# Channel sums of several jobs in succession, in free z banks, with a new job order and more adds by DMA

**Profiler page.** The page is one execution under the profiler, slowest core; times in us unless marked ns, Lnnn a source line. Parts: engine busy times, 40 slices in busy tenths (PEclk is TensorE's granted clock), DMA queues, the critical chain, the costliest instruction groups (busy, mean ns, idle before and its releaser), DMA issues.

```text
span 111.3 us, 2057 instructions; the slowest of 8 cores (110.6 to 111.3 us)
## 1 busy us (share of the span) xinstructions
PE 99.4 (89%) x554; PEld 58.6 (53%) x554; DVE 97.0 (87%) x228; ACT 74.1 (67%) x195; POOL 67.4 (61%) x144
## 2 busy tenths in 40 slices
PE   4997976989999999999999999999999999967900
PEld 3756442634447455455475656754745755734500
DVE  2056798998899998999979999999999999999990
ACT  4005959999899998896983997987269377430000
POOL 5000608409367999269588787999707694899000
PEclk9999999999999999999999999999999999999997
DMA  2999999999995096999349949399594564989846
GB/s 60 223 243 315 324 333 326 346 306 355 349 318 232 11 187 129 188 270 371 129 82 187 237 166 187 132 399 263 151 253 79 212 127 103 404 159 331 331 189 263
DMA packets 6553, 25.81 MB, mean 232 GB/s; under 512 B 784, under 2 KB 784, under 8 KB 6544
## 3 DMA queue, kind: packets, MB, share of 16 engines
q1 hardware_dynamic: 5040, 19.79, 50.3%
q0 software_dynamic: 1504, 5.91, 27.9%
HBM read 10.36 MB, written 9.44 MB: 178 GB/s over the span
## 4 chain that ended last, share of the span: by engine, by line
PE 43%; DVE 25%; issue 12%; POOL 11%; ACT 5%; DVEq 1%; ACTq 0%; POOLq 0%
PE z_ps L428 25%; DVE z_ps L536 12%; POOL s_wide L367 11%; PE rows_ps L412 11%; DVE x_sb L544 6%; PE z_ps L435 6%; ACT s_rows L340 2%; DVE y_sb L536 2%; PE stat_ps L403 2%; ACT s_rows L312 1%; ACT act_junk L320 1%; DVE beta L517 1%; DVEq L168 1%; DVE var L489 1%; DVE inv_var L492 1%
## 5 line engine op out<-in xcount | busy, mean ns | idle before, releaser
L367 POOL PARTITION_BROADCAST s_wide<-s_rows x128 | 60.1, 590 | 33.2 <-ACT s_rows L340 29.0
L428 PE MATMUL z_ps<-x_sb,wt 128*128 128x288 f32 x256 | 73.2, 423 | 2.1 <-DVE x_sb L544 1.9
L428 PEld LDWEIGHTS z_ps<-x_sb,wt 128*128 128x128 f32 x256 | 45.1, 189 | 25.6 <-issue 9.3
L320 ACT ACTIVATE act_junk<-x_sb 128x1152 bf16<-128x1152 f32 x31 | 35.7, 1154 | 2.5 <-DVE x_sb L544 2.4
L536 DVE SCALAR_TENSOR_TENSOR z_ps<-z_ps,beta,s_wide 128x576 f32<-128x576 f32 x44 | 35.6, 816 | 1.5 <-POOL s_wide L367 1.0
L544 DVE TENSOR_TENSOR x_sb<-z_ps,x_sb 128x576 f32<-128x576 f32 x44 | 32.5, 750 | 0.4
L412 PE MATMUL rows_ps<-x_sb,summing 128*32 128x288 f32 x256 | 22.2, 418 | 1.5 <-ACT s_rows L312 1.1
L312 ACT ACTIVATE s_rows<-rows_ps 128x288 f32<-128x288 f32 x32 | 12.8, 401 | 11.7 <-PE rows_ps L412 11.0
L340 ACT ACTIVATE s_rows<-s_rows,s_bias,inv_var 128x288 f32<-128x288 f32 x32 | 19.1, 618 | 1.8 <-DVE s_bias L495 1.8
L536 DVE SCALAR_TENSOR_TENSOR y_sb<-z_ps,beta,s_wide 128x576 f32<-128x576 f32 x20 | 15.9, 809 | 0.9 <-PE z_ps L428 0.8
L412 PEld LDWEIGHTS rows_ps<-x_sb,summing 128*32 128x32 f32 x256 | 5.1, 107 | 13.9 <-issue 9.9
(11 more groups left out here) (27 smaller groups left out, 26.0 us busy)
## 6 DMA issues: line engine op xcount, KB each, us to landing
x_sb<-x SPq DMA_DIRECT2D x16, 576.0 KB, 16.7
out<-x_sb SPq DMA_DIRECT2D x15, 576.0 KB, 3.1
x_sb<-y_sb POOLq DMA_DIRECT2D x10, 576.0 KB, 5.3
w_in<-w SPq DMA_DIRECT2D x2, 448.0 KB, 9.2
out<-x_sb SPq DMA_DIRECT2D x2, 288.0 KB, 2.3
b_in<-b POOLq DMA_DIRECT2D x2, 3.5 KB, 8.1
```

The lines of the kernel that those rows point to most:

```text
L320: nc.scalar.activation(act_junk[:, n % 2], x_sb[:, jobs[p][1]], ACT.Square, accum_out=x_sums[:, 1, column:column + 1]).then_inc(squared, 1)
L367: nc.gpsimd.partition_broadcast(s_wide[:, p % S_RING, ROW * j:ROW * (j + 1)], s_rows[row, p % ROW_RING], channels=C).then_inc(s_spread, 1)
L428: mm = nc.tensor.matmul(z_of(p, a)[:, k], wt[:, layer], unit_of(x_sb[:, g], a)[:, k], start=True, stop=True)
```

**Starting point.**

| | before |
|---|---|
| median (2 runs) | 113.89 us (113.88 to 113.91) |
| profiled execution, its own time | 113.24 us |
| its span, slowest core | 111.3 us (cores 110.6 to 111.3) |
| PE busy | 99.4 us (89%) |
| DVE busy | 97.0 us (87%) |
| ACT busy | 74.1 us (67%) |
| POOL busy | 67.4 us (61%) |
| DMA, share of 16 engines, queue q1 and q0 | 50.3% and 27.9% |

**Task.**

```python
def _gn(v, G=32, eps=1e-5):
    B_, H_, W_, C_ = v.shape
    g = v.reshape(B_, H_, W_, G, C_ // G)
    m = jnp.mean(g, axis=(1, 2, 4), keepdims=True)
    s = jnp.var(g, axis=(1, 2, 4), keepdims=True)
    return ((g - m) / jnp.sqrt(s + eps)).reshape(v.shape)

def conv(x, kernel_w, kernel_b):               # the parts that reach the result
    kern = jnp.einsum('bchw,fc->bfhw', x, kernel_w) + kernel_b[None, :, None, None]
    kern = kern.reshape(B, O, K, H, W)
    return jnp.einsum('bchw,bokhw->bohw', x, kern)   # sum_c x_c * sum_k kern_ok

x = x + conv(_gn(x), w0, b0)
x = x + conv(_gn(x), w1, b1)
```

**Modification.**

- 17 of the 32 jobs put their row sums into a bank of a z unit that is not in use, not into `rows_ps`. The sums then wait for that unit to be free, and the products that use the unit next wait until ScalarE has copied the sums out.
- With that, the channel sums of several jobs stand behind one another in TensorE's list (places that differ only in their decimals); 15 sums follow another job's directly that way.
- Two more jobs are added by DMA: both of layer 0, groups 10 and 11 (slots 15 and 16). In all there are 12 such jobs in the lists shown, before 10.
- `S_RING` goes from 3 to 4 and `Y_RING` from 4 to 5; the second layer's weights are loaded behind group 4 and no longer behind group 2; the sum of their rows is taken at a place of its own.
- The order of jobs, the sizes of the chains and all places are new.

```diff
@@ -31,51 +31,53 @@
 
 
 
-ORDER = "00010110000011010110100010111111"
-CHAIN_SIZES = (1, 2, 2, 3, 3, 3, 2, 5, 3, 3, 2, 3)
-ADDED_BY = ("vvvvvvvvvvvvvvvv", "ddddddvdddvdvvvv")
+ORDER = "00010001101000100110011010111111"
+CHAIN_SIZES = (1, 2, 2, 3, 3, 4, 2, 4, 3, 3, 2, 3)
+ADDED_BY = ("vvvvvvvvvvddvvvv", "dddddddvddvdvvvv")
 SQUARE0_ON_DVE = (0,)
 
...
-
-S_PLACES = (-0.98, 1.02, 2.02, 4.02, 4.06, 6.02, 7.02, 8.02, 9.02, 10.02, 11.02, 14.02, 15.02, 17.02, 18.02, 19.02,
-    20.02, 21.02, 23.04, 24.02, 25.02, 29.02, 30.02, 33.02, 35.02, 40.02, 42.02, 45.02, 46.02, 47.02, 52.02, 53.02)
...
-W_PE_PLACES = {('warm up', 0): -0.99, ('rows', 0): 0.02}
...
+
+S_PLACES = (-0.98, 1.02, 2.02, 2.06, 2.08, 4.04, 5.02, 5.04, 10.02, 10.04, 12.02, 15.02, 15.04, 15.06, 19.02, 19.04,
+    19.06, 23.02, 26.02, 26.04, 27.02, 32.02, 32.04, 32.06, 41.02, 41.04, 41.06, 46.02, 46.04, 52.02, 53.02, 53.04)
...
+W_PE_PLACES = {('warm up', 0): -0.99, ('rows', 0): 0.02, ('rows', 1): 4.02}
+ROWS_IN_Z = {2: (3, 0), 3: (4, 0), 6: (6, 0), 8: (11, 0), 11: (17, 0), 12: (17, 1), 15: (20, 0), 16: (21, 0), 18:
+    (27, 0), 21: (33, 1), 22: (34, 0), 23: (34, 1), 25: (42, 0), 27: (47, 0), 28: (48, 0), 30: (54, 0), 31: (55, 0)}
 
...
 OTHER_DVE_PLACES = {('square', 0): -0.98, ('taps', 0): -0.96, ('biases', 0): -0.92, ('rows', 0): -0.84, ('biases',
-    1): 1.62, ('taps', 1): 1.7}
-LATE_ADDS = {(8, 0): 17.02, (8, 1): 18.02, (16, 0): 33.02, (22, 0): 45.02, (23, 0): 47.04, (26, 0): 53.02, (28, 0):
-    57.04, (29, 0): 59.02, (29, 1): 60.02, (30, 1): 62.02, (31, 0): 63.02}
-RESIDUAL_PLACES = {5: 31.02, 6: 39.02, 3: 40.02, 12: 57.02, 13: 60.02, 15: 70.02, 18: 81.02, 20: 95.02, 24: 103.02,
-    27: 115.02}
-
-STORE_ORDER = (2, 0, 1, 3, 6, 5, 4, 7, 8, 9, 10, 12, 11, 13, 14)
+    1): 1.02, ('taps', 1): 1.72, ('rows', 1): 2.02}
+LATE_ADDS = {(2, 0): 5.08, (5, 0): 11.02, (5, 1): 12.02, (6, 1): 14.02, (11, 0): 23.02, (12, 1): 26.06, (20, 0):
+    41.04, (25, 0): 51.02, (29, 0): 59.02, (29, 1): 60.02, (30, 1): 62.02, (31, 0): 63.02}
+RESIDUAL_PLACES = {3: 19.02, 8: 39.02, 7: 41.02, 10: 58.02, 14: 65.02, 15: 70.02, 16: 73.02, 17: 82.02, 18: 83.02,
+    22: 100.02, 24: 106.02, 27: 116.02}
+
+STORE_ORDER = (0, 2, 1, 3, 4, 5, 7, 6, 8, 9, 10, 12, 11, 13, 14)
 
 WARM_UP = (14,)
 X_AHEAD_OF_W = 1
-W1_AFTER = 2
+W1_AFTER = 4
 
 ROW_RING = 12
-S_RING = 3
-Y_RING = 4
+S_RING = 4
+Y_RING = 5
 Z_RING = 3
 
 ROW_AT = 48
@@ -279,6 +281,13 @@
         def z_of(p, a):
             return z_ps[:, (UNITS * p + a) % Z_RING, :, 0:Z_COLS]
 
+        def rows_of(p):
+
+            if p in ROWS_IN_Z:
+                unit, bank = ROWS_IN_Z[p]
+                return z_ps[:, unit % Z_RING, bank, 0:ROW]
+            return rows_ps[:, 0:ROW]
+
         block = ctx.enter_context(nc.Block())
 
         @block.sync
@@ -309,7 +318,7 @@
                 column = plan.column[layer, g]
                 act.wait_ge(rows_summed, p + 1)
                 wait(act, s_spread, ROWS * (p + 1 - ROW_RING))
-                nc.scalar.activation(s_rows[:, p % ROW_RING], rows_ps[:, 0:ROW], ACT.Copy,
+                nc.scalar.activation(s_rows[:, p % ROW_RING], rows_of(p), ACT.Copy,
                                      accum_out=x_sums[:, 0, column:column + 1]).then_inc(rows_kept, 1)
 
             def square(p):
@@ -385,13 +394,15 @@
         def _(pe):
             def sum_rows(l):
                 pe.wait_ge(wt_ready[l], 1)
+                if l == 1:
+                    wait(pe, step_done, len(STEPS) * plan.first_of_1)
                 nc.tensor.matmul(row_ps[l], wt[:, l], one_col[:], start=True, stop=True).then_inc(row_summed, 1)
 
             def add_channels(n):
 
                 wait(pe, step_done, len(STEPS) * n)
                 if n == plan.first_of_1:
-                    sum_rows(1)
+                    pe.wait_ge(row_ready[1], 1)
                 of, at = span(n)
                 for job in jobs[of]:
                     p = slot[job]
@@ -403,25 +414,35 @@
                 nc.tensor.matmul(stat_ps[:, 0:2 * at.stop].rearrange("p (j g) -> p j g", j=2), averaging[:],
                                  x_sums[:, :, of], start=True, stop=True).then_inc(stat_ready, 1)
 
-            def channel_sums(p):
-
-                if p > 0:
-                    wait_rows_kept(pe, p - 1)
-                wait_x(pe, p)
-                for j in range(ROWS):
-                    mm = nc.tensor.matmul(rows_ps[QUADRANT * j:QUADRANT * (j + 1), 0:ROW], summing[:],
-                                          x_sb[:, jobs[p][1], ROW * j:ROW * (j + 1)], start=True, stop=True)
-                mm.then_inc(rows_summed, 1)
-
-            def products(p, a):
-                layer, g = jobs[p]
-                before = UNITS * p + a - Z_RING
+            def wait_z_free(unit):
+
+                before = unit - Z_RING
                 if before == -1:
                     pe.wait_ge(row_ready[0], 1)
                 elif before >= 0 and added_by(before // UNITS) != "v":
                     pe.wait_ge(y_ready, before + 1)
                 elif before >= 0:
                     pe.wait_ge(added, added_count(before // UNITS, before % UNITS))
+
+            def channel_sums(p):
+
+                last = max((q for q in range(p) if q not in ROWS_IN_Z), default=None)
+                if p in ROWS_IN_Z:
+                    wait_z_free(ROWS_IN_Z[p][0])
+                elif last is not None:
+                    wait_rows_kept(pe, last)
+                wait_x(pe, p)
+                for j in range(ROWS):
+                    mm = nc.tensor.matmul(rows_of(p)[QUADRANT * j:QUADRANT * (j + 1)], summing[:],
+                                          x_sb[:, jobs[p][1], ROW * j:ROW * (j + 1)], start=True, stop=True)
+                mm.then_inc(rows_summed, 1)
+
+            def products(p, a):
+                layer, g = jobs[p]
+                wait_z_free(UNITS * p + a)
+                for q, (unit, _) in ROWS_IN_Z.items():
+                    if unit == UNITS * p + a:
+                        wait_rows_kept(pe, q)
                 wait_x(pe, p)
                 pe.wait_ge(wt_ready[layer], 1)
                 for k in range(Z_BANKS):
@@ -480,8 +501,6 @@
 
                 if name == "variance":
                     dve.wait_ge(mean_squared, n + 1)
-                    if n == plan.first_of_1:
-                        keep_rows(1)
                     op = nc.vector.scalar_tensor_tensor(out=step_ps("var", at), in0=mean_sq, scalar=EPS,
                                                         in1=squared_mean[:, of], op0=ALU.add, op1=ALU.subtract)
                 if name == "guarded variance":
```

More of the change, by code:

```diff
@@ L29 @@
 LAYERS = 2
-ORDER = "00010110000011010110100010111111"
-CHAIN_SIZES = (1, 2, 2, 3, 3, 3, 2, 5, 3, 3, 2, 3)
-ADDED_BY = ("vvvvvvvvvvvvvvvv", "ddddddvdddvdvvvv")
+ORDER = "00010001101000100110011010111111"
+CHAIN_SIZES = (1, 2, 2, 3, 3, 4, 2, 4, 3, 3, 2, 3)
+ADDED_BY = ("vvvvvvvvvvddvvvv", "dddddddvddvdvvvv")
 SQUARE0_ON_DVE = (0,)
-ROWS_PLACES = (-0.98, 0.04, 0.08, 2.02, 2.06, 2.16, 3.04, 4.04, 4.08, 5.02, 5.06, 7.1, 9.04, 9.08, 10.06, 10.1,
-    10.14, 13.02, 13.06, 13.1, 14.06, 15.04, 16.04, 17.06, 20.06, 23.02, 23.06, 23.12, 23.16, 26.06, 27.04, 27.08)
@@ L48 @@
-STAT_PLACES = (-0.96, 2.04, 5.02, 9.04, 12.02, 18.04, 23.02, 28.02, 34.02, 43.02, 48.02, 54.02)
-W_PE_PLACES = {('warm up', 0): -0.99, ('rows', 0): 0.02}
-STEP_PLACES = ((-0.94, -0.9, -0.88, -0.86, -0.82, -0.78, -0.76, -0.74),
[11 rows of a table removed]
-OTHER_DVE_PLACES = {('square', 0): -0.98, ('taps', 0): -0.96, ('biases', 0): -0.92, ('rows', 0): -0.84, ('biases',
-    1): 1.62, ('taps', 1): 1.7}
-LATE_ADDS = {(8, 0): 17.02, (8, 1): 18.02, (16, 0): 33.02, (22, 0): 45.02, (23, 0): 47.04, (26, 0): 53.02, (28, 0):
-    57.04, (29, 0): 59.02, (29, 1): 60.02, (30, 1): 62.02, (31, 0): 63.02}
@@ L67 @@
-RESIDUAL_PLACES = {5: 31.02, 6: 39.02, 3: 40.02, 12: 57.02, 13: 60.02, 15: 70.02, 18: 81.02, 20: 95.02, 24: 103.02,
-    27: 115.02}
-STORE_ORDER = (2, 0, 1, 3, 6, 5, 4, 7, 8, 9, 10, 12, 11, 13, 14)
+ROWS_PLACES = (-0.98, 0.06, 0.1, 0.16, 2.02, 2.12, 2.16, 3.04, 5.02, 6.02, 7.06, 7.16, 8.02, 10.04, 10.08, 10.1,
+    10.14, 14.04, 14.1, 14.14, 15.02, 17.06, 17.08, 17.1, 22.04, 22.06, 22.08, 24.02, 25.02, 28.08, 28.1, 28.12)
+SQUARE_PLACES = (None, 0.04, 0.08, 2.04, 0.12, 2.06, 2.1, 3.02, 7.04, 4.04, 7.02, 4.08, 7.12, 10.02, 7.14, 7.08,
+    10.06, 11.02, 15.04, 13.02, 14.06, 16.04, 17.02, 14.08, 20.04, 20.02, 22.02, 23.06, 23.02, 28.04, 26.04, 28.06)
@@ new lines @@
+MEAN_SQUARE_PLACES = (-0.96, 0.14, 2.08, 4.02, 7.1, 10.12, 14.02, 16.02, 19.02, 22.1, 26.02, 28.14)
+ROOT_PLACES = (0.02, 0.18, 2.14, 4.06, 8.04, 10.16, 14.12, 17.04, 19.04, 23.04, 28.02, 29.02)
+S_PLACES = (-0.98, 1.02, 2.02, 2.06, 2.08, 4.04, 5.02, 5.04, 10.02, 10.04, 12.02, 15.02, 15.04, 15.06, 19.02, 19.04,
+    19.06, 23.02, 26.02, 26.04, 27.02, 32.02, 32.04, 32.06, 41.02, 41.04, 41.06, 46.02, 46.04, 52.02, 53.02, 53.04)
+STAT_PLACES = (-0.96, 2.04, 4.06, 7.02, 13.02, 19.08, 23.04, 29.02, 34.02, 42.02, 47.02, 54.02)
```

**Effect.** Change in run time: -0.41%.

| | before | changed |
|---|---|---|
| median of all executions | 113.88 us (39) | 113.3 us (40) |
| ratio, 95% interval | | 0.9959 (0.9944 to 0.9975) |
| profiled execution: its own time, span of its slowest core | 113.24, 111.3 us | 113.54, 110.2 us |
| span of the slowest core, median over executions | 111.8 us (24) | 110.2 us (40) |
| time of an execution less that span, median | 2.0 us | 3.1 us |

In some executions of any of these kernels the cores of one die show a lower granted clock and are some per cent slower; ratios, and the medians of spans in this table, leave those out. The rows on the span already hold half of the story: the schedule became 1.6 us shorter, the execution only 0.5 us (0.41% of 113.9).

The account below looks back on a forecast made before the run. TensorE was taken to bound the kernel up to about 60 us, VectorE behind. Gains of 0.8 + 3.0 = 3.8 us less 1.2 us of new waits leave 2.6: 113.9 - 2.6 = 111.3 us, between 109.2 and 113.7 us 8 times in 10.

Parts of the forecast that it names:

- TensorE as the engine that sets the pace up to 60 us: Up to about 60 us the chain of waits runs through TensorE without a gap; VectorE idles 1.0 us in ten.
- Four adds off VectorE in the second half are worth their full 3.0 us: Second half: two more jobs added by DMA take four adds of 750 ns off VectorE, 3.0 us gained.
- VectorE sets the whole second half: Behind about 60 us VectorE sets the pace, busy 9.95 us in ten; TensorE does 52 matmuls, 65 before.
- Sums behind another's save TensorE 0.10 us each, 0.8 us in all: Each change from sums to products costs TensorE some 0.10 us; 8 of 15 sums fall in its half, 0.8 us gained.
- 1.2 us come back as new waits, for z units and for ScalarE's copies: Sums need a z unit earlier, products wait for ScalarE's copy, perhaps behind a square: 1.2 us taken off the gain.
- the strongest rival: Late ScalarE copies and lent z units stall both engines, 0.3 us at 17 places: 5.1 lost, 115.2 us; no separate chance.

**Why the prediction was right in direction and wrong in size.**

The forecast was 111.3 us, 2.6 us faster; measured was 113.3 us, 0.5 us faster. The prediction named TensorE as the engine that sets the pace up to 60 us and VectorE behind. The first holds; the second fails from 60 to 68 us of the changed kernel, where the chain of waits still runs through TensorE. Its steps, one by one (a unit is half a job; VectorE multiplies 64 of them in order, and stretches are times between the starts of its multiplies):

- **Four adds off VectorE in the second half are worth their full 3.0 us.** This is the step that failed, and it is the largest term. VectorE did lose the four adds (32.5 to 29.5 us busy), but only two of them were worth anything. The two jobs newly added by DMA are the 16th and 17th, called 15 and 16. With both jobs' adds on VectorE the stretch up to and with job 15 (units 16 to 32) took 22.43 us, and 21.03 us with the DMA: 1.40 us for two adds of 0.75. With job 16's adds on VectorE the next stretch (units 32 to 40) took 10.91 us, and 11.04 us with the DMA. The four were thus worth 1.3 us behind unit 2 (89.24 less 87.93 us), not 3.0. Where job 16 lies, TensorE comes out of a group of three channel sums of 1.59 us, then works through products and a statistics matmul until past 70 us without a real pause, and VectorE waits 1.01 and 0.64 us for the first two units; its idle time from 60 to 70 us rose from 0.17 to 1.84 us. With job 16's adds back on VectorE the wait of 1.01 us was 0.36 us and the stretch no longer. The kernel with job 16's adds on VectorE stood at 0.9937 of the kernel before, the changed one at 0.9959.
- **VectorE sets the whole second half.** This was read from one stretch of 10 us, in which VectorE was busy for 9.95 us. TensorE wasn't far behind: in the changed kernel it needs 0.97 us for a unit of products plus 0.48 to 0.82 us for each job's sums, 2.4 to 2.8 us a job, where VectorE needs 1.6 us for a job's two multiplies without its adds and 3.1 us with them, statistics not counted. Once a job's adds are gone, TensorE is the slower one. That its matmuls fell from 65 to 52 in 10 us did not show that it had time to spare: from 60 to 70 us of the kernel before it was busy for 10.00 us and VectorE for 9.83.
- **Sums behind another's save TensorE 0.10 us each, 0.8 us in all.** Sized wrongly, and in the other direction. A sum that stands alone costs 0.62 us and 0.10 us at both of its borders, one behind another 0.48 us: 0.34 us saved, and for the eight such sums that were counted an estimate of 2.7 us. The price of 0.10 us came from taking a unit as 1.07 us, half of two in a row; it is 0.97 us with 0.10 us at each border. With VectorE keeping all first-layer adds, units 2 to 32 took 44.23 us against 46.39 before, 2.2 us less, though two more adds lie in them. How much of this is the sums and how much the new order was not taken apart.
- **1.2 us come back as new waits, for z units and for ScalarE's copies.** More came back, and mostly elsewhere. The head (unit 0 to unit 2) takes 6.79 us in place of 5.85. Units 40 to 56, where VectorE is busy but for 0.49 us, take 22.32 us in place of 21.24: the time that its small statistics steps add there (24 instructions in place of 23, overlap with their neighbours left out) rose from 2.62 to 3.22 us, and its idle time from 0.16 to 0.49 us. Together 2.0 us. That nearly cancels the 2.2 us of order and sums. The bank lent to the third job's sums has at most 0.2 us of the 0.94 us at the head; what else costs time there stays open.
- **Left out: the part of an execution outside its span.** It went from 2.0 to 3.1 us, which took 1.1 of the 1.6 us that the span gained. Nothing in the profile before could price it. Added waits on TensorE in the kernel before left it at 1.9 us, repeated waits taken out of the changed kernel brought it to 2.4 us, with a schedule 0.3 us longer; its cause is not settled.

The main cause of the measured outcome is that TensorE was right behind VectorE, so that of the four adds only the two of one job paid, 1.40 us in place of 3.0. What is left is a balance: order and sums gave 2.2 us and that job 1.4 us; 0.94 us at the head, 1.08 us from unit 40 to 56 and 1.1 us outside the span took most of it back, for 0.5 us. Without the two DMA jobs the rest of the change measured 1.0114 of the kernel before (1.0029 to 1.0199), the whole change 0.9959, so that one job decides whether the kernel gets faster.

Nor was the strongest rival right, that sums in z units stall both engines at 17 places for 5.1 us: the matmuls of sums in z units have 1.3 us of idle time ahead of them in all. With all sums in their own bank at the same places the kernel took 128.0 us, and with the group of three sums pulled apart the cores whose clock stayed at 1.00 took 12.71 us from unit 32 to 40 in place of 11.04.

**What to carry to other kernels.**

Where two engines are both nearly full, here at 89 and 87%, work taken off the one that sets the pace is worth only the distance to the other, stretch by stretch: add up the other engine's work in that very stretch before pricing the gain. An add handed to a DMA pays only if the order keeps readers off its result for the issue and the landing; an in-order engine that meets it too soon stops everything behind it (here ScalarE for 6.2 us, and VectorE with it for 5.6 us). Compare the span and the whole time separately, since a shorter schedule need not be a shorter execution.

**What the runs showed that was not expected.**

- A program has its own constant outside the span, within some 0.4 us of its median in every execution: 2.0 us before, 3.1 us changed, 1.9 to 3.2 us in the variants.
- Channel sums of 32 columns of weights, four to a job, start their next group without waiting for the last: 0.48 us for each group behind another against 0.62 us alone. The Trainium skill, "TensorE: Matmul & The Clock Gate", "Packing small matmuls — row/col tiling", says that matmuls in different tiles of the array run at once. This trace agrees, as 24 matmul records of the sums of three jobs, 414 ns each on average, take 1.59 us together.
- Behind the first few units the schedule of these two kernels repeats to 0.03 us on eight cores; their spans differ by how late the first units start and by the time from VectorE's end to the span's end (2.7 to 3.1 us).
- The granted clock followed small changes of the schedule. With the three sums pulled apart, two to four cores of one die stood at a mean clock of 0.83 to 0.93 in each of six executions (0.81 behind 75 us in the profile), which the changed kernel's profile does not show; that kernel took 118.2 us. Behind the idle stretch that a DMA wait on ScalarE made, it was 0.50, and that kernel took 129.8 us. What brought it to 0.81 is not shown, and of the 5 and 16 us the part that is the clock's was not taken apart.
